# Starting attention scores behind 42 instead of 48 maximum tiles, with small tables on SyncE and short unread matmuls in the lead

## What was changed

The lead before score 0 becomes 42 tiles. At scores 6, 14 and 22 three maximum tiles stand beside the score instead of one, so that the lead is 48 from there on. The first turn stands before tile 34 instead of 38. The ten small DMAs go from ScalarE's queue to SyncE's: five behind the second shift, five behind the third. On ScalarE the first shift copy goes ahead of the second value read. The two unread matmuls of 512 columns after tiles 31 and 35 become six of 256 columns after tiles 31, 33, 35, 37, 39 and 41, in the bank of score 0.

```diff
--- before.py
+++ after.py
@@ -78,14 +78,13 @@
     STEPS = GH * CPB
     SCORES = UNITS * STEPS
     BANKS, MAX_BANKS = 3, 4
-    LEAD = STEPS + 16
-    TURN_AT = 6
+    LEAD, LEAD_GROWS_AT = STEPS + 10, (6, 14, 22)
+    TURN_AT, FIRST_TURN_AT = 6, STEPS + 2
     ALONE = (UNITS - 1) * STEPS - 8
     TAIL_PAIRS, PROJECT_AT = 3, ALONE + 2 * GH
     PROBS = 12
     QUERY, KEY = 0, 1
 
-    COPY_AT = (TURN_AT - LEAD) % STEPS
     INVERT_AT = STEPS - 8
 
     SIDES = ((KEY, 0), (QUERY, 1), (KEY, 1), (QUERY, 0))
@@ -93,7 +92,7 @@
     PLACED += [(3, j) for j in range(GROUPS)]
     FIRST, BATCH_OF = 3, 2
     VALUES_AT, VALUE_READ_BEHIND = (3, 7, 11, 15, 23, 27, 31, 35), 10
-    WARM_AT = (31, 35)
+    WARM_FROM = 31
 
     MOVES = [(0, 0), (1, 0), (0, 1), (1, 1)] + [(t, side) for t in range(2, len(PLACED)) for side in range(2)]
     SCORE_HEADS, MAX_HEADS = (2, 0, 3, 1), (0, 2, 1, 3)
@@ -195,21 +194,27 @@
 
 
 
-        turn_before = {}
-        for m in range(STEPS, (UNITS + 1) * STEPS):
+        turn_before = {FIRST_TURN_AT: 0}
+        for m in range(2 * STEPS, (UNITS + 1) * STEPS):
             if m % STEPS == TURN_AT:
                 turn_before[m] = m // STEPS - 1
+
+        tiles_beside, more_tiles = [], LEAD
+        for n in range(SCORES):
+            count = 3 if n in LEAD_GROWS_AT else 1
+            tiles_beside.append(range(more_tiles, more_tiles + count))
+            more_tiles += count
+
+        def turns_beside(n):
+            return [turn_before[m] for m in tiles_beside[n] if m in turn_before]
 
         score_ring = [("place", t) for t in range(len(PLACED))]
         for m in range(LEAD):
             if m in turn_before:
                 score_ring.append(("turn", turn_before[m]))
         for n in range(SCORES):
-            if n % 2 and n + LEAD in turn_before:
-                score_ring.append(("turn", turn_before[n + LEAD]))
-            score_ring.append(("score", n))
-            if n % 2 == 0 and n + LEAD in turn_before:
-                score_ring.append(("turn", turn_before[n + LEAD]))
+            turns = [("turn", u) for u in turns_beside(n)]
+            score_ring += turns + [("score", n)] if n % 2 else [("score", n)] + turns
 
         def score_bank(what, n):
             if what == "score" and n >= ALONE:
@@ -274,11 +279,14 @@
             sp.dma_start(held["residual"][:], io["x"].rearrange("(t c p) d -> p t c d", c=CPT, p=P)).then_inc(consts_loaded, 16)
             load_tables([name for name in later if name not in SMALL])
             move_shift(1)
+            load_tables(SMALL[:5])
             for u in range(1, UNITS):
                 gather_sums(u - 1)
                 spread_inverses(u - 1)
                 if u + 1 < UNITS:
                     move_shift(u + 1)
+                if u == 1:
+                    load_tables(SMALL[5:])
             sp.wait_ge(consts_loaded, LOADS * 16)
             for k in range(2):
                 sp.wait_ge(shift_loaded[k], UNITS // 2 * SHIFTS * 2 * 16)
@@ -392,12 +400,8 @@
                 read_placed(t, side)
                 if (t, side) == (VALUE_READ_BEHIND, 1):
                     read_value(0)
+            copy_shift(0)
             read_value(1)
-            copy_shift(0)
-            for name in SMALL:
-                rows = io[name].shape[0]
-                for copy in range(COPIES.get(name, 1)):
-                    act.dma_start(held[name][copy * rows:(copy + 1) * rows], io[name]).then_inc(consts_loaded, 16)
             for u in range(UNITS):
                 for kb in range(CPB):
                     for h in range(GH):
@@ -413,8 +417,8 @@
                                                  scale=float(1.0 / np.sqrt(np.float32(HD)))).then_inc(probs_ready, at_once)
                         if u > 0 and (kb, h) == (0, GH - 1):
                             read_out(u - 1)
-                        if u + 1 < UNITS and kb * GH + h == COPY_AT:
-                            copy_shift(u + 1)
+                        for turned_unit in turns_beside(n):
+                            copy_shift(turned_unit)
             read_out(UNITS - 1)
             for f in range(HIDDEN_IN_TAIL):
                 act.wait_ge(h_done, f + 1)
@@ -518,8 +522,8 @@
                     pe.wait_ge(value_read, 1)
                 nc.tensor.matmul(out_ps[:, c * P:(c + 1) * P], xt[:, k, c * P:(c + 1) * P], w[:, 4], start=True, stop=True).then_inc(value_done, 1)
 
-            def keep_warm(bank):
-                nc.tensor.matmul(score_ps[:, bank], outs[:, 1, 0:P], outs[:, 1], start=True, stop=True)
+            def keep_warm(bank, columns):
+                nc.tensor.matmul(score_ps[:, bank, 0:columns], outs[:, 1, 0:P], outs[:, 1, 0:columns], start=True, stop=True)
 
             def max_tile(m):
                 u, qb, keys, at = tile_at(m)
@@ -566,8 +570,8 @@
                 last.then_inc(turn_done, 1)
 
             def beside(m):
-                if m % STEPS == TURN_AT and 0 < m // STEPS <= UNITS:
-                    turn(m // STEPS - 1)
+                if m in turn_before:
+                    turn(turn_before[m])
                 if m < SCORES:
                     max_tile(m)
 
@@ -630,7 +634,7 @@
 
             pe.wait_ge(warm_set, 1)
             for bank in range(2):
-                keep_warm(bank)
+                keep_warm(bank, N)
             for i in range(len(SIDES)):
                 project(i)
             pe.wait_ge(place_ready, 2 * TERMS)
@@ -645,10 +649,10 @@
                     more += BATCH_OF
                 if m in VALUES_AT:
                     project_values(VALUES_AT.index(m))
-                if m in WARM_AT:
-                    if m == WARM_AT[0]:
-                        score_bank_free("turn", 0)
-                    keep_warm(score_bank("turn", 0))
+                if m >= WARM_FROM and m % 2:
+                    if m == WARM_FROM:
+                        score_bank_free("score", 0)
+                    keep_warm(score_bank("score", 0), N // 2)
             for u in range(UNITS):
                 j, half = unit_at(u)
                 pe.wait_ge(shift_loaded[u % 2], (u // 2 + 1) * SHIFTS * 2 * 16)
@@ -656,14 +660,16 @@
                     for at, h in enumerate(SCORE_HEADS):
                         n = u * STEPS + kb * GH + at
                         if at % 2:
-                            beside(n + LEAD)
+                            for m in tiles_beside[n]:
+                                beside(m)
                         score_bank_free("score", n)
                         if n == 0:
                             pe.wait_ge(place_read, len(MOVES))
                         nc.tensor.matmul(scores_of(n), k_[rows_of(h), pair_of(j, h), kb * P:(kb + 1) * P],
                                          q[rows_of(h), pair_of(j, h), half * N:(half + 1) * N], start=True, stop=True).then_inc(scored, 1)
                         if at % 2 == 0:
-                            beside(n + LEAD)
+                            for m in tiles_beside[n]:
+                                beside(m)
                         before = (u, kb - 1) if kb > 0 else (u - 1, CPB - 1)
                         if at % 2 and n >= GH:
                             if before[0] * STEPS + before[1] * GH < ALONE:
```

## The program it belongs to

```python
q = rope(x @ wq.T + bq)          # (b, 16, 1024, 8)
k = rope(x @ wk.T + bk)
v = x @ wv.T + bv
scores = jnp.einsum('bhqd,bhkd->bhqk', q, k) / jnp.sqrt(8)
attn = jax.nn.softmax(scores, axis=-1)
out = jnp.einsum('bhqk,bhkd->bhqd', attn, v)   # then out @ wo.T + bo
x = layernorm(x + attention(x))
x = layernorm(x + feed_forward(x))             # relu, 512 wide
x = layernorm(x + retention(x))                # 8 heads of 128, group norm
x = layernorm(x + coupling(x))                 # 3 cycles of a small network
```

## The kernel as it stood

| what | value |
|---|---|
| time, median of 3 | 382.17 us (381.92 to 382.99) |
| profiled execution | 381.28 us, span of its slowest core 379.3 us |
| busy of the span, core 6 | PE 92%, VectorE (DVE) 69%, ScalarE (ACT) 65%, GpSimd (POOL) 24% |
| 40 to 50 us | PE busy 7.72 us, DVE 9.90, ACT 1.26, granted clock 0.85 |
| 50 to 60 us | PE busy 9.82 us, DVE 7.84, ACT 6.45, granted clock 0.64 |
| 80 to 120 us | PE busy 39.57 us, DVE 36.98, ACT 34.67, granted clock 1.00 |
| 46 to 47, 47 to 48 us | granted clock 0.98, 0.50; PE busy 0.37, 0.58 us |
| 56 to 57, 57 to 58, 58 to 59 us | granted clock 0.50, 0.90, 1.00 |

### Its profile

How to read it: one execution, slowest core, us unless ns; L and a number is a source line. 1 busy time by engine, 2 the same in 40 slices (tenths; PEclk the granted TensorE clock), 3 DMA queues, 4 the chain that set the end, 5 groups by cost and what they waited for, 6 DMA issues and landing times. The chain is left out here.

```text
span 379.3 us, 6725 instructions; the slowest of 8 cores (376.5 to 379.3 us)
## 1 busy us (share of the span) xinstructions
PE 350.4 (92%) x2556; PEld 204.6 (54%) x2556; DVE 261.1 (69%) x451; ACT 247.7 (65%) x462; POOL 91.4 (24%) x146
## 2 busy tenths in 40 slices
PE   7788789999999999999999998899999999996991
PEld 2344243333333333333335275889999999995651
DVE  0788979999999999999900426564436445589574
ACT  1199338888888888888897844644543463762562
POOL 2731100001010403503010402553432153133244
PEclk9899959999999999999999999999999999998555
DMA  6100067010000000010000000000000000000000
GB/s 164 71 0 0 4 227 234 6 31 3 14 19 3 29 4 31 2 31 4 23 10 29 3 2 1 3 0 2 0 2 1 2 0 2 2 0 2 1 1 28
DMA packets 10568, 9.38 MB, mean 25 GB/s; under 512 B 4936, under 2 KB 7656, under 8 KB 10408
## 3 DMA queue, kind: packets, MB, share of 16 engines
q1 hardware_dynamic: 9064, 8.86, 7.7%
q10 hardware_dynamic: 1472, 0.09, 0.3%
HBM read 8.45 MB, written 0.32 MB: 23 GB/s over the span
## 5 line engine op out<-in xcount | busy, mean ns | idle before, releaser
L468 DVE TENSOR_REDUCE b_half_max<-ps 128x2 f32<-128x1024 f32 x128 | 151.1, 1218 | 13.0 <-PE ps L537 12.5
L412 ACT ACTIVATE b_early<-ps 128x512 f32<-128x512 f32 (+1 forms) x236 | 136.3, 634 | 28.5 <-PE ps L663 16.3
L663 PE MATMUL ps<-b_q,b_k 64*128 64x512 f32 x256 | 89.9, 455 | 0.3 <-DMA b_q<-b_shift_t 0.3
L537 PE MATMUL ps<-b_k,b_q 64*128 64x512 f32 x256 | 84.3, 467 | 4.1 <-DVE b_half_max L468 2.9
L589 PE MATMUL ps<-b_early,b_v 128*9 128x256 f32 (+1 forms) x888 | 76.9, 418 | 2.2 <-ACT b_outs L374 1.3
L663 PEld LDWEIGHTS ps<-b_q,b_k 64*128 64x128 f32 x256 | 37.7, 189 | 55.6 <-ACT b_early L412 44.1
L537 PEld LDWEIGHTS ps<-b_k,b_q 64*128 64x128 f32 x256 | 34.7, 190 | 13.2 <-DVE b_half_max L468 8.1
L302 POOL TENSOR_TENSOR held_attended<-b_outs,a_xt 128x512 f32<-128x512 f32 x7 | 8.9, 1274 | 128.3 <-DMA a_xt<-inverse_rows 128.3
L589 PEld LDWEIGHTS ps<-b_early,b_v 128*9 128x9 f32 x888 | 13.2, 88 | 42.6 <-issue 21.5
L1340 DVE SCALAR_TENSOR_TENSOR d_state<-d_state,held_keep,ps 128x512 f32<-128x512 f32 x14 | 10.5, 748 | 30.5 <-PE ps L1607 29.5
L1032 ACT ACTIVATE d_qkv<-ps 128x256 f32<-128x256 f32 x32 | 11.9, 382 | 25.9 <-DVE d_by_sin L1220 25.9
(11 more groups left out here) (230 smaller groups left out, 510.4 us busy)
## 6 DMA issues: line engine op xcount, KB each, us to landing
a_xt<-inverse_rows SPq DMA_DIRECT2D x7, 256.0 KB
held_wqkv<-in_wqkv SPq DMA_DIRECT2D x1, 1536.0 KB, 8.4
a_xt<-in_xT SPq DMA_DIRECT2D x2, 256.0 KB, 4.7
b_early<-in_cos SPq DMA_DIRECT2D x2, 256.0 KB, 7.0
b_early<-in_sin SPq DMA_DIRECT2D x2, 256.0 KB, 7.4
b_q<-b_shift_t SPq DMA_DIRECT2D x32, 4.0 KB
held_residual<-in_x SPq DMA_DIRECT2D x1, 512.0 KB, 7.7
held_w<-in_w SPq DMA_DIRECT2D x2, 256.0 KB, 6.4
```

The source lines that it names most:

```text
L412: nc.scalar.activation(target, source, ACT.Exp, scale=float(1.0 / np.sqrt(np.float32(HD)))).then_inc(probs_ready, at_once)
L468: nc.vector.tensor_reduce(half_max[:, u % 2, qb, keys, at - 1:at + 1], max_ps[:, bank - 1:bank + 1], AX.X, ALU.max).then_inc(max_read, 1)
L537: nc.tensor.matmul(max_ps[:, m % MAX_BANKS], q[rows_of(hh), pair_of(j, hh), first:first + P], k_[rows_of(hh), pair_of(j, hh), keys * N:(ke ...
L663: nc.tensor.matmul(scores_of(n), k_[rows_of(h), pair_of(j, h), kb * P:(kb + 1) * P], q[rows_of(h), pair_of(j, h), half * N:(half + 1) * N] ...
```

## Forecast, written ahead of the run

The shift chain sets the first score's start, ScalarE's exponentials the pace behind it. With the clock kept, 1.6 + 1.5 - 0.4 = 2.7 us less gives 379.6 us, range 378.2 to 381.6.

## Timing with the edit

New time over old: 0.9932, so faster.

The kernel after takes 379.57 us (median; 382.05 us for the kernel before in the same runs), ratio 0.9932 with an interval of 0.9903 to 0.996. It is faster by 2.5 us. One execution of the kernel after, in which one die ran at a lower clock, is left out of the ratio.

What follows compares the result with a forecast made beforehand.

Steps and rivals of the forecast that it cites:

- The clock: In the first scores, full clock holds (55%), saving about 1.2 us of ScalarE's idling and 0.3 of the first score's latency.
- PE would stand 2 us until the shift lands: Before the first score, PE's gaps are filled to about 46.5, then PE stands some 2 us until the DMA lands.
- The earlier start is worth 1.6 us: At the first score: the turn issues at about 42.3, the shift lands at 48.5 or a little earlier, 1.6 us earlier.
- six maximum tiles behind it cost VectorE 0.4: After the start, six moved maximum tiles add three VectorE reductions at 1.14 us a pair; 0.4 us lost.
- a forecast of 1.2: Whole kernel with the clock lost: about 1.2 us less.
- nearly level: Up to score 22, VectorE needs about 14.2 us, ScalarE 13.3 plus latency; 0.4 us lost.
- ScalarE's queue: At the first shift, ScalarE's queue no longer carries small tables beside it, so the shift lands at 48.5 or a little earlier.
- SyncE delays nothing: Small tables on SyncE start behind the second shift and delay nothing.
- The way to slower: At scores 6, 14, 22, three-tile groups wait for VectorE and at half clock starve ScalarE: 383.6 us; slower 0.06.

## Review

### Why the prediction came out right, and which of its steps did not

The forecast of 379.6 us, with a range of 378.2 to 381.6, met 379.57. In what follows a split is VectorE's step behind the last maximum tile of a unit, and a copy is ScalarE's copy of the turned maxima, behind which the shift's DMAs go out. Times of several cores are from one execution each.

The main cause of the 2.5 us: VectorE, which reduces the maximum tiles, is no longer starved in the first scores, since TensorE keeps its full clock there and ScalarE is free to take the first exponentials; and with the smaller lead two scores fewer stand ahead of the second copy. From the first split to the second the mean of the cores fell from 20.45 to 19.32 us, from the second split to the second copy from 4.05 to 2.85, together 2.3 us. In the mean 0.3 us were given back at the second shift, on the slowest core 1.9. The total came out by luck in part: the forecast had two sizes wrong that cancel, the start and what VectorE takes back of it.

**The clock: right, and somewhat smaller than its 1.5 us.** The forecast gave 55% that full clock holds. It held on all eight cores. Before, PE was busy 0.37 us in the microsecond ahead of the fall to 0.50 at 47 us; now it is busy in all of 42 to 50 us. With the two long unread matmuls put back the clock fell again and the kernel took 383.1 us (before 382.3 in those runs, ratio 0.9999). The gain stands in VectorE's idle time, 1.46 us in the mean before and 0.2 after, and 1.1 us between the splits. The Trainium skill, "TensorE: Matmul & The Clock Gate", section "What's actually happening", says that the throttled state is the default and that activity releases it; by that rule the trace agrees, as the clock fell behind sparse matmuls and stayed where unread ones filled the gaps.

**PE would stand 2 us until the shift lands: wrong.** That step took the 5.1 us between the end of the copy and the first score before for a DMA's trip. Now 3.76 us lie between them and PE stands for nothing: the last unread matmul runs straight into the first score. On six of the eight cores before, the first score came 5.18 to 5.19 us behind the copy's start with no wait marked: PE was still working off its queue of maximum tiles, which VectorE paces. On the two others, the profile's slowest among them, it came 5.67 and 5.71 us behind, with a wait of 0.3 us for the DMA. With only the small tables moved off ScalarE and 48 tiles kept, it was 5.18 or 5.19 us on all eight. With them put back in the kernel after it grew from 4.35 to 4.63 in the median, 5.84 at most. So small DMAs beside the shift do lengthen its trip on some cores, as the forecast supposed, but its size came from the wrong cause.

**The earlier start is worth 1.6 us and six maximum tiles behind it cost VectorE 0.4: both sizes wrong, their difference nearly right by luck.** The kernel after but with the lead of 48 kept shows both terms at full clock. There the first score came 3.2 us later than in the kernel after, so the start was worth twice what was booked. But from the first score to the second copy it took 14.65 us, where the kernel after takes 16.54: VectorE takes back 1.9 us. What is left is 1.3 us, against a forecast of 1.2. VectorE and ScalarE had been called nearly level, 14.2 against 13.3 us up to score 22; in the kernel after 15.9 us went by from the first score to the second turn, which stands at that score, VectorE reduced for 19 us with a gap of 0.2, and PE waited 0.70 and 0.16 us for it. The later start moved the second split by only 0.08 us, to 19.40. The 1.3 us lie almost wholly behind that split: with a lead of 42 more scores run while VectorE reduces, and five scores and not seven stand between the last maximum tile of the second unit and the second turn. The time of that kernel was 380.6 us (ratio 0.9954 where the whole change has 0.9932, so 0.8 us of 382 between them), with intervals that overlap.

**ScalarE's queue: the effect on the DMA seen, the greater one missed.** The small tables mattered for ScalarE's own time. Put back, they occupy it from 43.66 to 49.96 us on one core, the first exponential waits, the clock falls again, and the kernel took 385.1 us, ratio 1.0066 to the kernel before, so 5.1 us of 382 behind the kernel after. The Trainium skill, "DMA: Bandwidth & Descriptors", section "Issuing engines are not separate DMA queues", says that issuing from several engines saves only the sequencer's time, usually small beside the transfer. Here that time, 6.3 us for ten tables, stands ahead of the exponentials and decides. Moved alone in the kernel before, the tables changed nothing (382.5 against 382.6 us); there the clock still fell.

**SyncE delays nothing: right of the small tables, wrong of the bulk loads ahead of them.** Scores that run earlier reach the second shift while SyncE still issues loads. On the slowest core of the profile PE stood 1.88 us for it, on another 0.58; before, two cores had stood 0.47 and 0.55. With the short matmuls added alone to the kernel before, five cores waited 0.6 to 1.9 us and the kernel got slower, 383.3 against 382.3 us. Putting the second shift ahead of part of the tables held another DMA back and took 385.7 us; what the wait itself is worth stays open.

**The way to slower: it did not happen, and where the clock was lost it came by another wait.** It named half clock with groups of three tiles that make PE wait for VectorE and so starve ScalarE, 383.6 us. With the old unread matmuls the clock was at half in the first scores and ScalarE did starve, but on the slowest core VectorE stood 5.1 us for PE, and PE's matmuls only 0.9 us for VectorE behind the first score. The splits were up to 24.4 us apart, and the kernel was level with the kernel before (ratio 0.9999, 0.997 to 1.0027) and not slower.

Not tested by themselves are the earlier first turn and the first copy's place ahead of the second value read; every kernel with either had both.

### What to carry to other kernels

Ask which engine paces a ramp before an earlier start is booked: here 3.2 us of start moved the second split by 0.08 us and the second copy by 1.3, while idle time of that engine came back nearly whole in the distance of the splits (1.25 us less of it, 1.13 us closer). Parts of such a change are not additive: the short matmuls alone made the kernel slower (ratio 1.0043), the table move alone made no difference (0.9987), and taking the one or the other out of the whole lost 2.6 or 5.1 us (ratios 0.9999 and 1.0066 against 0.9932, times 382). When a stage is moved earlier, look in each issuing engine's queue for what now stands ahead of its first instruction and ahead of the next small transfer.

### What the runs showed of the hardware that was not expected

- Issuing ten small DMAs took ScalarE 6.3 us on one core (43.66 to 49.96): 0.33 to 0.63 us for each but one, which took 1.70. SyncE's bulk loads, one of 1.5 MB among them, were under way meanwhile; on another core two small ones took 2.78 us together.
- SyncE's issue of the same list of bulk loads took at most 18.6 us on one core (44.78 to 63.35, core 5) and 22.8 us on another (45.38 to 68.18, core 4) in one execution of the kernel after. The cores differ by more than the whole gain, so a shift behind that list lands on time on one core and late on another.
- On the slowest core before, the granted clock was 1.00 from 20 to 46 us and then fell without a complete stop of PE: 0.37 us busy in each microsecond from 45 to 47 was followed by 0.50 at 47 us. It stayed there until 57 us, though PE was busy throughout from 51.
